# Attention scores made in both layouts, with block operands laid by SBUF-to-SBUF transfers

### Which function is being tuned?

```python
q = (x @ wq).reshape(b, n, heads, dh).transpose(0, 2, 1, 3)
k = (ctx @ wk).reshape(b, j, heads, dh).transpose(0, 2, 1, 3)
v = (ctx @ wv).reshape(b, j, heads, dh).transpose(0, 2, 1, 3)
sim = jnp.einsum('bhid,bhjd->bhij', q, k) * dh ** (-0.5)
a = jax.nn.softmax(sim, axis=-1)
out = jnp.einsum('bhij,bhjd->bhid', a, v)
...
x = _attn(h1, h1, q1, k1, v1, o1_w, o1_b, heads) + x       # self
x = _attn(h2, context, q2, k2, v2, o2_w, o2_b, heads) + x  # cross
```

### What was edited?

- Scores are made twice. `scores` has queries down and the maxima are taken from it. `scores_turned` has keys down, so its exponentials are already laid out for `weighted`. `turn_p` and the copies of the transposed probabilities go.
- Each score bank is one 128-row matmul of 512 columns against a block-diagonal operand (`kB`, `qB`): head r of four has only rows 32r to 32r+23 filled. SyncE lays these by transfers from SBUF to SBUF, eight an item; the rest of the operand is zeroed once by ScalarE.
- The negated maxima, split in two fp32r parts by GpSimd, are transposed and laid by two more transfers as two contraction rows of `qB`, against rows of ones in the keys. The exponential needs no bias then and takes a whole bank at a time.
- The sums come from columns of ones in the padded values; numerators and sums are transposed together, divided, and transposed back.
- The copies of the transposed stacks move from VectorE to ScalarE. The pipeline spans more stages (-4 to 18 rather than -3 to 16), and the feed-forward and last weights are loaded in nine chunks between the block transfers.

```diff
...
+        self.turned = sb("turned", [128, T_BUFS, 2 * GROUPS, N])
+        self.kB, self.qB = sb("kB", [128, 2, GROUPS, 4, N]), sb("qB", [128, 2, GROUPS, 4, N])
...
-    p, pT = sb("p", [N, 2, 5, 512]), sb("pT", [128, 5, 512])
...
+    V_BUFS, RING = 5, 12
+    negmax, parts = sb("negmax", [N, 2, H]), sb("parts", [N, 2, H], F32R)
+    mT = sb("mT", [2 * H, 2, N])
+    pT = sb("pT", [128, RING, 512])
+    v, vpad = sb("v", [128, V_BUFS, D]), sb("vpad", [128, 2, H, 32])
...
+    S, T, PV, QKV, TURN, TURN2 = M.ps[0:2], M.ps[2:4], M.ps[4], M.ps[5], M.ps[6], M.ps[7]
...
+        def key_blocks(j):
+            sp.wait_ge(turned_copied, 3 * (j + 1))
+            if j >= 2:
+                sp.wait_ge(s_done, 5 * (j - 1))
+            else:
+                sp.wait_ge(blank, j + 1)
+            for r in range(4):
+                rows = slice(32 * r, 32 * r + 24)
+                sp.dma_start(blocks.kB[rows, j % 2, :, r, :].bitcast(F32), blocks.turned[rows, j % T_BUFS, 5:10, :].bitcast(F32))\
+                  .then_inc(kB_loaded[j % 2], 16)
...
+        def query_blocks(j):
+            sp.wait_ge(turned_copied, 3 * (j + 1))
+            if j >= 2:
+                sp.wait_ge(t_done, 5 * (j - 1))
+            else:
+                sp.wait_ge(blank, 3 + j)
+            for r in range(4):
+                rows = slice(32 * r, 32 * r + 24)
+                sp.dma_start(blocks.qB[rows, j % 2, :, r, :].bitcast(F32), blocks.turned[rows, j % T_BUFS, 0:5, :].bitcast(F32))\
+                  .then_inc(qB_loaded[j % 2], 16)
...
+        def maxima(j):
+            sp.wait_ge(mT_ready, j + 1)
+            for s in range(2):
+                to = blocks.qB[24 + s:25 + s, j % 2, :, :, :].rearrange("p g r n -> p (g r) n").bitcast(F32)
+                sp.dma_start(to, mT[H * s:H * s + H, j % 2, :]).then_inc(qB_loaded[j % 2], 16)
+        def order(i, at):
+            at(query_blocks, i)
+            at(maxima, i)
+            at(key_blocks, i + 3)
+            weights_at(i)
+        stages(order, FIRST, LAST)
...
+        def split_max(j):
+            pool.wait_ge(s_reduced, 5 * (j + 1))
+            if j >= 1:
+                pool.wait_ge(max_turned, j)
+            pool.tensor_copy(parts[:, 0, :], negmax[:, j % 2, :]).then_inc(parts_ready, 1)
+            pool.wait_ge(parts_ready, 2 * j + 1)
+            pool.tensor_tensor(parts[:, 1, :], negmax[:, j % 2, :], parts[:, 0, :].bitcast(F32), ALU.subtract)\
+                .then_inc(parts_ready, 1)
...
+        def blank_blocks(buffer, u):
+            if u == 0 and buffer is blocks.kB:
+                act.wait_ge(M.zero_ready, 1)
+            for g in range(GROUPS):
+                last = act.activation(buffer[:, u, g, :, :], M.zero[:, :].unsqueeze(2).broadcast_to([128, 4, N]), ACT.Copy)
+            last.then_inc(blank, 1)
...
-        def exps(j, c):
-            u = j % 2
-            act.wait_ge(s_reduced, 5 * j + c + 1)
-            if j >= 2:
-                act.wait_ge(p_turned, 5 * (j - 2) + c + 1)
-                if c == 0:
-                    act.wait_ge(rec_ready, j - 1)
-            nk = keys(j)
-            for k, n in enumerate(heads(c)):
-                last = act.activation(p[:, u, c, 128 * k:128 * k + nk], score_bank(j, c)[:, 128 * k:128 * k + nk], ACT.Exp,
-                                      bias=negmax[:, 4 * c + k:4 * c + k + 1], accum_out=sums[:, u, n:n + 1])
-            last.then_inc(p_ready, 1)
...
+        def copy_turned(j, part):
+            act.wait_ge(turned, 3 * j + part + 1)
+            if j >= T_BUFS:
+                act.wait_ge(t_done, 5 * (j - T_BUFS + 1))
+            a, b = TURN_PARTS[part]
+            bank = (TURN, TURN, TURN2)[part]
+            act.activation(blocks.turned[:, j % T_BUFS, a:b, :], bank[:, 0:128 * (b - a)].rearrange("p (g n) -> p g n", n=N),
+                           ACT.Copy).then_inc(turned_copied, 1)
...
+        def exps(j, g):
+            n = 5 * j + g
+            act.wait_ge(t_done, n + 1)
+            if n >= RING:
+                act.wait_ge(pv_done, n - RING + 1)
+            act.activation(pT[0:keys(j), n % RING, :], T[n % 2][0:keys(j), :], ACT.Exp).then_inc(p_ready, 1)
+        def copy_num(j):
+            act.wait_ge(pv_done, 5 * (j + 1))
+            if j >= 1:
+                act.wait_ge(num_turned, j)
+            act.activation(numS[:, :], num, ACT.Copy).then_inc(num_copied, 1)
...
+            at(exps, i - 1, 0)
+            at(copy_num, i - 2)
+            at(exps, i - 1, 1)
+            at(copy_turned, i + 3, 0)
+            at(exps, i - 1, 2)
+            at(copy_turned, i + 3, 1)
+            at(exps, i - 1, 3)
+            at(copy_turned, i + 3, 2)
+            at(copy_aT, i - 2)
+            at(exps, i - 1, 4)
+            at(high_halves, i + 4)
+            midway(i)
...
+        def copy_max(j):
+            dve.wait_ge(max_turned, j + 1)
+            if j >= 2:
+                dve.wait_ge(qB_loaded[j % 2], loads(j - 2, Q_LOADS))
+            dve.tensor_copy(mT[:, j % 2, :], TURN2[0:2 * H, 0:N]).then_inc(mT_ready, 1)
...
+        def divide(j):
+            dve.wait_ge(num_turned, j + 1)
+            by_head = num_turned_ps.rearrange("p (h c) -> p h c", c=32)
+            dve.reciprocal(rec[:, :, :], by_head[:, :, 24:27]).then_inc(rec_ready, 1)
+            dve.wait_ge(rec_ready, j + 1)
+            if j >= 1:
+                dve.wait_ge(a_turned, j)
+            dve.tensor_tensor(a[:, :, :].rearrange("p b (r i d) -> p (b r) i d", i=3, d=DH),
+                              by_head[:, :, 0:24].rearrange("p h (i d) -> p h i d", d=DH),
+                              rec[:, :, :].unsqueeze(3).broadcast_to([N, 8, 3, DH]), ALU.mult).then_inc(a_ready, 1)
...
+        def scores(j, g):
+            n = 5 * j + g
+            if n >= 2:
+                pe.wait_ge(s_reduced, n - 1)
+            if g == 0:
+                pe.wait_ge(turned_copied, 3 * (j + 1))
+                pe.wait_ge(kB_loaded[j % 2], loads(j, K_LOADS))
+            pe.matmul(S[n % 2][:, :], blocks.turned[:, j % T_BUFS, g, :], blocks.kB[:, j % 2, g, :, :].rearrange("p r n -> p (r n)"),
+                      start=True, stop=True).then_inc(s_done, 1)
+        def turn_max(j):
+            pe.wait_ge(parts_ready, 2 * (j + 1))
+            pe.wait_ge(turned_copied, 3 * min(j + 3, J))
+            before_max(pe, j)
+            pe.transpose(TURN2[0:2 * H, 0:N], parts[:, :, :].rearrange("p s n -> p (s n)").bitcast(F32), M.ident[:, :])\
+              .then_inc(max_turned, 1)
...
+        def scores_turned(j, g):
+            n, nk = 5 * j + g, keys(j)
+            if n >= 2:
+                pe.wait_ge(p_ready, n - 1)
+            if g == 0:
+                pe.wait_ge(qB_loaded[j % 2], loads(j, Q_LOADS))
+            pe.matmul(T[n % 2][0:nk, :], blocks.turned[:, j % T_BUFS, GROUPS + g, 0:nk],
+                      blocks.qB[:, j % 2, g, :, :].rearrange("p r n -> p (r n)"), start=True, stop=True).then_inc(t_done, 1)
+        def weighted(j, g):
+            pe.wait_ge(p_ready, 5 * j + g + 1)
+            if g == 0:
+                pe.wait_ge(v_ready, 2 * (j + 1))
+                if j >= 1:
+                    pe.wait_ge(a_ready, j)
+            nk, at = keys(j), 128 * place(g)[0]
+            for r in range(4):
+                last = pe.matmul(num[32 * r:32 * r + 32, at:at + 128], vpad[0:nk, j % 2, 4 * g + r, :],
+                                 pT[0:nk, (5 * j + g) % RING, 128 * r:128 * r + 128], start=(g == 0), stop=(g in (2, 4)),
...
+            at(weighted, i - 2, 4)
+            at(scores_turned, i - 1, 0)
+            at(scores_turned, i - 1, 1)
+            at(turn_max, i)
+            at(turn_num, i - 2)
+            at(turn_stack, i + 3, 0)
             at(scores, i + 1, 0)
...
+            at(scores_turned, i - 1, 2)
+            at(project_out, i - 3)
+            at(weighted, i - 1, 0)
...
+            def weights_at(i):
+                if -3 <= i < -3 + FF_CHUNKS:
+                    M.ff_w.load(sp, d, i + 3)
+                elif -3 + FF_CHUNKS <= i < -3 + FF_CHUNKS + LAST_CHUNKS:
+                    M.last_w.load(sp, d, i + 3 - FF_CHUNKS)
...
```

More of the change, by code:

```diff
@@ L32 @@
 NORM_STEPS = 4
-ON_VECTOR = (1, 3)
 LAST_ON_VECTOR = (0, 2)
@@ L38 @@
 SCORES_AT = 3
-NORMS_AHEAD = (J - 4, J - 3, J - 2, J - 1)
+NORMS_AHEAD = range(J - 4, J + 2)
 AT_ONCE = 2
@@ L55, with __init__ @@
 class Pack:
-    def __init__(self, nc, ctx, name, pieces):
-        self.name, self.pieces = name, pieces
+    def __init__(self, nc, ctx, name, pieces, chunks=1):
+        self.name, self.pieces, self.chunks = name, pieces, chunks
         self.width = sum(cols for _, cols in pieces)
@@ L272, in attention, with place, loads @@
     turned, turned_copied, s_done, s_reduced = (sem(n) for n in ("turned", "turned_copied", "s_done", "s_reduced"))
[L273 to L281, removed]
+    kB_loaded, qB_loaded = [sem("kB_loaded0"), sem("kB_loaded1")], [sem("qB_loaded0"), sem("qB_loaded1")]
```

(210 more changed lines are left out.)

359 lines of the change are left out of this document (125 added, 234 removed).

### What did one profiled run look like?

The page is one execution under the profiler, slowest core; times in us unless marked ns, Lnnn a source line. Parts: engine busy times, 40 slices in busy tenths (PEclk is TensorE's granted clock), DMA queues, the critical chain, the costliest instruction groups (busy, mean ns, idle before and its releaser), DMA issues.

```text
span 347.1 us, 8225 instructions; the slowest of 8 cores (336.6 to 347.1 us)
## 1 busy us (share of the span) xinstructions
PE 321.6 (93%) x2624; PEld 240.1 (69%) x2624; DVE 228.8 (66%) x611; ACT 240.5 (69%) x1099; POOL 136.2 (39%) x307
## 2 busy tenths in 40 slices
PE   0379999999999999999999969999999999999995
PEld 0146767777677777777777647878777777877674
DVE  1756648887889888898888654423366666666673
ACT  1027849988899988899888943321687777777771
POOL 6551213734555575565644477112211330222000
PEclk9999999999999999999999989999999999999997
DMA  6980000000000000000000000000000000000000
GB/s 104 286 311 3 3 1 2 3 6 2 2 2 2 3 1 3 1 2 2 1 3 2 3 1 0 2 0 2 1 1 2 11 12 0 12 11 1 9 11 22
DMA packets 3370, 7.34 MB, mean 21 GB/s; under 512 B 416, under 2 KB 2592, under 8 KB 3072
## 3 DMA queue, kind: packets, MB, share of 16 engines
q1 hardware_dynamic: 3328, 6.81, 7.0%
HBM read 6.16 MB, written 0.66 MB: 20 GB/s over the span
## 4 chain that ended last, share of the span: by engine, by line
PE 90%; DMA 3%; DVE 3%; ACT 2%; issue 1%; SPq 0%; DVEq 0%; ACTq 0%
PE bank L637 14%; PE bank L624 11%; PE bank L657 8%; PE bank L607 6%; PE bank L1352 5%; PE bank L1349 5%; PE bank L1365 4%; PE bank L590 3%; PE bank L938 3%; DMA self_pack_sb<-in_self_pack 3%; PE bank L1402 3%; PE bank L620 2%; PE bank L1324 2%; PE bank L923 2%; PE bank L1435 2%; PE bank L1422 1%
## 5 line engine op out<-in xcount | busy, mean ns | idle before, releaser
L416 ACT ACTIVATE p_a<-bank,negmax_a 128x128 f32<-128x128 f32 (+1 forms) x320 | 112.5, 396 | 9.9 <-DVE negmax_a L489 9.8
L416 ACT ACTIVATION_READ_ACCUMULATOR p_a<-bank,negmax_a 128x1 f32 x320 | 76.3, 238 | 0.0
L489 DVE TENSOR_REDUCE negmax_a<-bank 128x4 f32<-128x512 f32 (+1 forms) x80 | 53.1, 664 | 6.2 <-PE bank L624 3.4
L637 PE MATMUL bank<-ident,p_a 128*128 128x128 f32 (+1 forms) x320 | 54.3, 295 | 0.3 <-ACT pT_a L425 0.3
L1137 ACT ACTIVATE p_l<-bank,negmax_l 128x116 f32<-128x116 f32 (+1 forms) x128 | 44.7, 355 | 7.7 <-DVE negmax_l L1203 6.6
L1203 DVE TENSOR_REDUCE negmax_l<-bank 96x2 f32<-96x256 f32 (+1 forms) x64 | 26.3, 410 | 28.4 <-PE bank L1349 15.4
L624 PE MATMUL bank<-kT_a,qT_a 32*128 32x128 f32 (+1 forms) x256 | 44.5, 300 | 0.0
L624 PEld LDWEIGHTS bank<-kT_a,qT_a 32*128 32x128 f32 x256 | 35.4, 201 | 12.4 <-issue 12.2
L637 PEld LDWEIGHTS bank<-ident,p_a 128*128 128x128 f32 (+1 forms) x320 | 35.0, 144 | 12.9 <-issue 10.1
L657 PE MATMUL bank<-pT_a,vpad_a 128*32 128x128 f32 (+1 forms) x640 | 34.8, 291 | 0.0
L425 ACT ACTIVATE pT_a<-bank 128x512 f32<-128x512 f32 (+1 forms) x48 | 30.4, 633 | 6.0 <-PE bank L637 6.0
(11 more groups left out here) (179 smaller groups left out, 717.4 us busy)
## 6 DMA issues: line engine op xcount, KB each, us to landing
ff_pack_sb<-in_ff_pack SPq DMA_DIRECT2D x1, 1685.0 KB, 16.1
last_pack_sb<-in_last_pack SPq DMA_DIRECT2D x1, 1360.0 KB, 19.5
self_pack_sb<-in_self_pack SPq DMA_DIRECT2D x1, 640.0 KB, 10.8
VEC<-in_vectors SPq DMA_DIRECT2D x1, 640.0 KB, 12.7
out<-yt_l SPq DMA_DIRECT2D x8, 80.0 KB, 1.6
X<-in_x SPq DMA_DIRECT2D x1, 480.0 KB, 8.2
cross_pack_sb<-in_cross_pack SPq DMA_DIRECT2D x1, 480.0 KB, 11.9
ctxT<-in_ctxT SPq DMA_DIRECT2D x1, 360.0 KB, 11.6
```

The source lines that it names most:

```text
L416: last = act.activation(p[:, u, c, 128 * k:128 * k + nk], score_bank(j, c)[:, 128 * k:128 * k + nk], ACT.Exp, bias=negmax[:, 4 * c + k:4 * ...
L489: dve.tensor_reduce(negmax[:, 4 * c:4 * c + 4], src, AX.X, ALU.max, negate=True).then_inc(s_reduced, 1)
L637: last = pe.transpose(PT[(u + c) % 2][0:nk, 128 * k:128 * k + N], p[:, u, c, 128 * k:128 * k + nk], M.ident[:, :])
```

### How long did it take before?

| what | before |
|---|---|
| time, median of 3 runs (range) | 349.4 us (348.37 to 349.43) |
| the profiled execution: time; span of its slowest core | 348.78 us; 347.1 us |
| PE / DVE / ACT / POOL busy, share of the span | 93% / 66% / 69% / 39% |
| first projection (L590) starts; first scores (L624) | 15.29 us; 24.01 us |
| a stage in the cross half, from the transpose of h_a (L575) to the next one | 150.07 to 160.64 us |
| first feed-forward matmul (L923) starts | 206.78 us |
| 14 to 110 us: PE / DVE / ACT busy | 92.37 / 71.95 / 71.66 us of 96 |
| 110 to 206 us: PE / DVE / ACT busy | 93.67 / 77.42 / 83.08 us of 96 |
| PSUM-to-SBUF copy of 128x512 on ACT (L425), mean of one | 0.633 us |
| maximum over a bank of 128x512 on DVE (L489), mean of one | 0.664 us |
| store of one 128x160 output tile (out<-yt_l), issue to landing | 1.6 us |

### What was expected?

TensorE was taken to bound the attentions. Stages saving 27 us, less some 3 us for filling and some 4 us for draining, left 20 us saved: 329 us, 80% range 315 to 348 us.

### Did it help?

Run time went up by 4.2%.

The changed kernel took 362.9 us (median of 10 runs, lowest 359.98), the kernel before 348.61 us beside it: a ratio of 1.042, 95% interval 1.034 to 1.050. It became slower by about 14 us, where 20 us less were forecast. Some runs of every kernel are some per cent slower, with one core or one die behind the others; the ratios leave these out, so they differ a little from the quotient of two medians.

A forecast was written before the change was run, and what follows sets the result against it.

The forecast's parts named there:

- Stages save 1.8 us each, 27 us in 15 of them: Attentions: a cross stage falls from 10.6 to 8.8 us, so 15 full stages save about 27 us.
- TensorE's own work: Attention stages: 6.0 us of work goes, ten fp32r matmuls and small transposes come, leaving 7.5 to 9.5 us a stage.
- ScalarE, priced at about 7 us: Attention stages: ScalarE swaps 20 short exponentials for whole banks and copies, about 7 us a stage, and does not bind.
- the allowance for waits between engines: Attention stages: five waits per stage between engines cost something, unpriced singly, within the 8.8 us put for a stage.
- That all 15 full stages save: Attentions: each of the 15 full stages, the last ones included, saves about 1.8 us.
- Filling costs some 3 us: Pipeline start: first keys must be laid by transfer before the first scores, some 3 us more.
- Draining costs 4 us: Pipeline end: one head-to-output chain of seven handovers in two thin stages, partly at a lower clock, some 4 us.
- The rival, slow small transfers at 12 us a stage: Attention stages: 960 pieces without overlap take 12 us, blocks arrive late, about 368 us; chance of slower 0.15.
- The 16 DMA engines, priced at 7 us of a stage: Block transfers: 960 pieces of 512 bytes at 0.117 us take 7 us a stage and barely fit.

### Why was the prediction wrong?

**The forecast was 20 us less; the kernel took 14 us more. The main cause is that the change pays outside its steady rhythm, at the start and in the last stages of the attentions, more than the rhythm gives back.** By the median of the cores the values of the first item are weighted 16.0 us later than before, ten steady stages give back 9.7 us, and the last three full stages cost 8.4 us. Undoing TensorE's wait for GpSimd in those last stages alone, by swapping two steps in GpSimd's program, brought the time from 362.9 to 347.3 us and the median span of the cores from 354.5 to 339.7 us, level with the 339.1 us of the kernel before. Reordering SyncE's transfers as well, which shortens the start (first item weighted at 53.7 us rather than 59.0), brought the time to 340.1 us, 0.7% faster than the kernel before.

- **"Stages save 1.8 us each, 27 us in 15 of them": this term missed by most.** Thirteen of the fifteen full stages saved 1.3 us together. In ten steady ones half of it was there: a stage fell from 10.65 to 9.68 us, not to 8.8. TensorE's own work, priced at 7.5 to 9.5 us, measured 7.8: its ten new matmuls of 512 columns cost 0.23 us in some neighbourhoods and 0.43 in others, as read. ScalarE, priced at about 7 us, was busy for 5.6 us and did not bind. What was too small is the allowance for waits between engines, 0.3 us above the middle of that range: two ScalarE steps (the copy of the numerators and the last exponential) with the issue around them hold TensorE for 1.7 us a stage, and the issue of transfers on SyncE for 0.2 more. Over ten stages this is 8 us short.
- **That all 15 full stages save: the last ones lost.** For the three stages up to the mark of item 13, 5.4 us less were forecast, and 8.4 us more came. No wait in stages 12 to 15 was foreseen, as only engine sums were compared, none of them but TensorE's near its limit. GpSimd was busy a third of the time and yet held TensorE for 2.7 us a stage, because a step that was ready (normalising ahead for the feed-forward) stood behind one that waited for the newest item. The clock then fell, to a mean of 0.71 in these stages on core 1 from 1.00 before them, so the matmuls behind the wait took up to twice as long. Both were mended together by the swap, wait and clock (0.82 to 0.89 on core 0), 15 us with what followed in the draining; how much each was worth by itself was not separated.
- **"Filling costs some 3 us": it cost 16.0 us.** The prediction counted one more transfer before the first scores. But a deeper pipeline costs a whole stage at its start, and there a stage is not the steady one: it is a chain of projection, copies, transposes and copies, 7.1 us. Behind it came stage 0, which has to wait for ScalarE, VectorE, GpSimd, and for six transfers that SyncE issues one by one, before the first turned scores start at 49.9 us (core 0). Before, there were no turned scores and no such transfers. That the transfers' order is part of it was shown (4 us less with SyncE reordered); the one more stage, 9 us up to the first scores, is read from the traces and was not undone.
- **"Draining costs 4 us": it cost less.** From the mark of item 13 to the feed-forward it is 19.6 us before and 20.4 after, and part of that goes with the wait and the clock: it is 15.7 with GpSimd reordered.
- **The rival, slow small transfers at 12 us a stage, did not come.** Its 368 us did not follow from it either: 15 stages of 12 rather than 10.6 us are 21 us more, and with the 7 us of filling and draining 377 us. The 16 DMA engines, priced at 7 us of a stage by a packet time of 0.117 us, are a third busy in steady stages, 3.3 us; a packet took 0.049 us on average. The transfers cost through SyncE's 0.8 us for each of ten, 8.1 us a stage (8.7 with a chunk of weights), which in a stage of 9.7 us leaves little room, and that time stayed the same with two fifths of the block bytes left out. In the steady stages this came to only 0.2 us each, at the start to 4 us. What sets this cost here is the number of transfers that one engine issues in a row, and the landing of the last, 2.1 us from its issue on.

Mending one of the two orders alone did not bring a gain: with GpSimd's the kernel was still 1.2% slower than before by its slowest core, which is the metric, with SyncE's 4.5%.

### What carries over to other kernels?

Price a deeper pipeline by its first items: write down the chain of one item through all engines and transfers, with nothing to overlap, and hold it against what the steady stages save, which here were only ten of sixteen. In each engine's fixed order ask of every step whether an earlier one waits for something newer than this step needs; an engine that is idle two thirds of the time can hold up the fullest one. And where many small transfers replace arithmetic, count them on the engine that issues them; the Trainium skill says that issuing from several engines saves only the sequencer's time ("Trainium Kernel Development and Optimization", section "Key Constraints"), and that time stood in the chain of waits here, above all at the start, though no run here issued from a second engine.

### What did the runs show of the hardware?

- A transfer between two places of SBUF held SyncE for 0.8 us, with 60 KB, with 36 KB and with the 10 KB of the maxima alike, while a load of 340 KB of weights held it for 0.56 us and an output store for 0.33 us. The cause was not looked for.
- The same fp32r matmul of 512 columns took 0.23 us from start to start behind some neighbours and 0.43 us behind others, in the changed kernel as in the kernel before, where it was 0.43 us for the score bank (L620) and 0.23 us in the feed-forward (L923).
- TensorE's granted clock was 1.00 in the 2 us behind the first of the waits of 2.5 to 2.7 us and 0.54 in the next 2.5 us (core 1). With GpSimd reordered, the longest waits in the same stages were 1.4 to 1.6 us; the clock there was 0.89 on core 0 and 1.00 on core 3.
